# The last pass of an attention and expert feed-forward layer, written out engine by engine

## The diff under test

The loop ends one attention pass earlier (`PASSES = range(LAST)`, with `LAST = 7`), and what stood in its last three passes is written out as a list of calls for each engine. The last pair's second batch has its scores in `ps_b` and `ps_d`, its four units have banks of their own, and the feed-forward part of pair 6 lies in the two score banks. The feed-forward part of pair 7 uses new buffers and the banks `ps_a` and `ps_d`, and all its steps, from the second normalisation on, are done for two tiles at a time. Its guards are computed on VectorE instead of GpSimd. The factors of y for pairs 6 and 7 are also computed in halves. The diff is cut; the new buffers, semaphores and those `end_` functions that are left out repeat the steps of the loop with the index range `half(k)`.

```diff
-STEPS = PAIRS + 4
+LAST = PAIRS - 1
...
-        std2, least2, eps2 = sb("std2", [P, PT]), sb("least2", [P, PT]), sb("eps2", [P, PT])
+        std2, least2, eps2 = sb("std2", [P, PT]), sb("least2", [P, 2, PT]), sb("eps2", [P, 2, PT])
...
+        stats_e, tmp_e = sb("stats_e", [P, PT, 6]), sb("tmp_e", [P, 3, PT])
+        ve_e, std_e, least_e, eps_e = sb("ve_e", [P, PT]), sb("std_e", [P, PT]), sb("least_e", [P, PT]), sb("eps_e", [P, PT])
...
+        last_s, last_bank = (ps_b, ps_d), (ps_c, ps_a, ps_b, ps_d)
+        ps_zl = [z[:, 0:2 * ZW].rearrange("p (t c) -> p t c", t=2) for z in (ps_s1, ps_s0)]
+        ps_ze = [z[:, 0:2 * ZW].rearrange("p (t c) -> p t c", t=2) for z in (ps_a, ps_d)]
+        gated_bank = (ps_b, ps_c)
         ps_z = [z[:, 0:2 * ZW].rearrange("p (t c) -> p t c", t=2) for z in (ps_z0, ps_z1)]
...
-        PASSES = range(PAIRS + 2)
+        def z_of(n, k):
+            return ps_zl[k] if n == LAST - 1 else ps_z[k]
+        def scores_of(n, u):
+            return last_s[u % 2] if n == LAST and u >= 2 else ps_s[u % 2]
+        def unit_of(n, u):
+            return last_bank[u] if n == LAST else unit_bank[u]
+        PASSES = range(LAST)
...
             def factors_z(n):
                 pool.wait_ge(varz, n + 1)
-                pool.tensor_tensor(var_z[:, :], var_z[:, :], eps2[:, :], ALU.add).then_inc(eps_z, 1)
+                if n == LAST - 1:
+                    pool.wait_ge(out_ready, 4 * n)
+                pool.tensor_tensor(var_z[:, :], var_z[:, :], eps2[:, n % 2, :], ALU.add).then_inc(eps_z, 1)
                 pool.wait_ge(eps_z, n + 1)
...
+            def end_factors_y(n, k):
+                pool.wait_ge(vary, 2 * n + k + 1)
+                if n == LAST:
+                    pool.wait_ge(x2_ready, 4 * n)
+                pool.tensor_tensor(rsy[:, half(k)], var_y[:, half(k)], power[:, half(k)], ALU.pow).then_inc(rstdy, 1)
+            def end_deviation(k):
+                pool.wait_ge(var2_e, k + 1)
+                pool.tensor_tensor(std_e[:, half(k)], ve_e[:, half(k)], root[:, half(k)], ALU.pow).then_inc(std_ready_e, 1)
+            def end_inverse_lengths(k):
+                pool.wait_ge(norm_ready_e, k + 1)
+                pool.tensor_tensor(inv_e[:, half(k)], norm_e[:, half(k)], power[:, half(k)], ALU.pow).then_inc(inv_ready_e, 1)
+            def end_factors_z(k):
+                pool.wait_ge(varz_e, k + 1)
+                pool.wait_ge(guards_e, k + 1)
+                pool.tensor_tensor(var_e[:, half(k)], var_e[:, half(k)], eps_e[:, half(k)], ALU.add).then_inc(eps_z_e, 1)
+                pool.wait_ge(eps_z_e, k + 1)
+                pool.tensor_tensor(rsz_e[:, half(k)], var_e[:, half(k)], power[:, half(k)], ALU.pow).then_inc(rstdz_e, 1)
...
+            end_factors_y(LAST - 1, 0)
+            inverse_lengths(LAST - 2)
+            end_factors_y(LAST - 1, 1)
+            deviation(LAST - 1)
+            scaled_guards(LAST - 1)
+            end_factors_y(LAST, 0)
+            end_factors_y(LAST, 1)
+            inverse_lengths(LAST - 1)
+            end_deviation(0)
+            end_deviation(1)
+            factors_z(LAST - 2)
+            end_inverse_lengths(0)
+            end_inverse_lengths(1)
+            factors_z(LAST - 1)
+            end_factors_z(0)
+            end_factors_z(1)
...
             def variance_z(n):
+                if n == LAST - 1:
+                    act.wait_ge(rstdz, n)
                 for t in range(PT):
                     act.wait_ge(z_done, n * 2 + t // 2 + 1)
-                    last = act.activation(sq_z[:, t, :], ps_z[t // 2][:, t % 2, RW:ZW], ACT.Square, scale=E ** -0.5,
+                    last = act.activation(sq_z[:, t, :], z_of(n, t // 2)[:, t % 2, RW:ZW], ACT.Square, scale=E ** -0.5,
                                           accum_out=var_z[:, t:t + 1])
                 last.then_inc(varz, 1)
...
+            def end_x2_copy(k):
+                act.wait_ge(x2t_done_e, k + 1)
+                act.activation(x2t_e[:, half(k), :].rearrange("p t c -> p (t c)"), ps_c[:, 2 * k * P:2 * (k + 1) * P], ACT.Copy).then_inc(x2t_out_e, 1)
+            def end_squares(k):
+                act.wait_ge(route_ready_e, k + 1)
+                act.activation(sq_e[:, half(k), :], route_e[:, half(k), 0:PROJ], ACT.Square).then_inc(squared_e, 1)
+            def end_exps(k):
+                act.wait_ge(logits_ready_e, k + 1)
+                act.activation(expl_e[:, half(k), :], logit_e[:, half(k), :], ACT.Exp).then_inc(exps_ready_e, 1)
+            def end_gated_copy(k):
+                act.wait_ge(dt_done_e, k + 1)
+                act.activation(gated_t_e[:, k, :], gated_bank[k][0:2 * LANE, 0:P], ACT.Copy).then_inc(dt_out_e, 1)
+            def end_variance_z(k):
+                act.wait_ge(z_done_e, k + 1)
+                for t in range(2):
+                    last = act.activation(sqz_e[:, 2 * k + t, :], ps_ze[k][:, t, RW:ZW], ACT.Square, scale=E ** -0.5,
+                                          accum_out=var_e[:, 2 * k + t:2 * k + t + 1])
+                last.then_inc(varz_e, 1)
...
+            squares(LAST - 2)
+            qkt_copy(LAST, 1)
+            exps(LAST, 0)
+            exps(LAST, 1)
+            probs_copy(LAST, 0)
+            variance_y(LAST - 1, 1)
+            exps(LAST, 2)
+            probs_copy(LAST, 1)
+            exps(LAST, 3)
+            probs_copy(LAST, 2)
+            x2_copy(LAST - 1)
+            expert_exps(LAST - 2)
+            probs_copy(LAST, 3)
+            variance_y(LAST, 0)
+            gated_copy(LAST - 2)
+            variance_y(LAST, 1)
+            squares(LAST - 1)
+            end_x2_copy(0)
+            variance_z(LAST - 2)
+            end_x2_copy(1)
+            expert_exps(LAST - 1)
+            end_squares(0)
+            end_squares(1)
+            gated_copy(LAST - 1)
+            end_exps(0)
+            end_exps(1)
+            variance_z(LAST - 1)
+            end_gated_copy(0)
+            end_gated_copy(1)
+            end_variance_z(0)
+            end_variance_z(1)
...
             def residual_y(n, t):
-                dve.wait_ge(rstdy, n + 1)
+                dve.wait_ge(rstdy, n + 1 if n < LAST - 1 else 2 * n - LAST + 2 + t // 2)
...
             def gates(n):
                 dve.wait_ge(route_link, n * 9 + 9)
+                if n == LAST - 1:
+                    dve.wait_ge(dt_done, n)
                 dve.tensor_tensor(gated[:, :, 0:RANK], picked[:, :, :], rank_wide(total), ALU.mult).then_inc(gated_ready, 1)
...
+            def end_stats(k, j):
+                dve.wait_ge(x2_ready, 4 * LAST + 2 * k + j + 1)
+                dve.bn_stats(stats_e[:, 2 * k + j, :], x_all[:, rows(LAST, 2 * k + j)]).then_inc(link_e, 1)
...
+            def end_variance(k):
+                h = half(k)
+                dve.wait_ge(square_e, k + 1)
+                dve.scalar_tensor_tensor(ve_e[:, h], tmp_e[:, 1, h], 1.0 / E, tmp_e[:, 2, h], ALU.mult, ALU.add).then_inc(var2_e, 1)
+            def end_guards(k):
+                h = half(k)
+                dve.wait_ge(var2_e, k + 1)
+                dve.tensor_scalar(least_e[:, h], ve_e[:, h], 1e-24, None, ALU.mult)
+                dve.tensor_scalar(eps_e[:, h], ve_e[:, h], EPS, None, ALU.mult).then_inc(guards_e, 1)
+            def end_bias(k):
+                h = half(k)
+                dve.wait_ge(std_ready_e, k + 1)
+                dve.tensor_tensor(bias_e[:, h, :], bias_b[:, :].unsqueeze(1).to_broadcast([P, 2, RW]),
+                                  std_e[:, h].unsqueeze(2).to_broadcast([P, 2, RW]), ALU.mult).then_inc(scaled_e, 1)
...
+            def end_logits(k):
+                h = half(k)
+                dve.wait_ge(below_ready_e, k + 1)
+                dve.wait_ge(inv_ready_e, k + 1)
+                dve.tensor_tensor(logit_e[:, h, :], below_e[:, h, :], half_wide(inv_e, k), ALU.mult).then_inc(logits_ready_e, 1)
...
+            def end_gates(k):
+                h = half(k)
+                dve.wait_ge(inverted_e, k + 1)
+                dve.wait_ge(picked_ready_e, k + 1)
+                dve.tensor_tensor(gated_e[:, h, 0:RANK], picked_e[:, h, :], half_wide(total_e, k), ALU.mult).then_inc(gated_ready_e, 1)
+            def end_residual_z(t):
+                dve.wait_ge(rstdz_e, t // 2 + 1)
+                dve.scalar_tensor_tensor(x_all[:, rows(LAST, t)], ps_ze[t // 2][:, t % 2, RW:ZW], rsz_e[:, t:t + 1],
+                                         x_all[:, rows(LAST, t)], ALU.mult, ALU.add).then_inc(out_ready, 1)
...
+            add_bias(LAST - 2, 1)
+            top_logit(LAST - 2)
+            row_max(LAST, 0)
+            square_sum(LAST - 2)
+            row_max(LAST, 1)
+            length(LAST - 2)
+            residual_y(LAST - 1, 0)
+            residual_y(LAST - 1, 1)
+            weights_sum(LAST - 1, 3)
+            below_top(LAST - 2)
+            add_head(LAST - 1, 3, 0)
+            add_head(LAST - 1, 3, 1)
+            stats_2(LAST - 1, 0)
+            keys(LAST - 2)
+            row_max(LAST, 2)
```

(253 more changed lines are left out.)

29 lines of the change are left out of this document (19 added, 10 removed).

## The computation

```python
# x: (16, 256, 128) float32, 2 heads of 64, experts of ranks 1, 2, 4, 8
x = x + _layernorm(attention(_layernorm(x)))
x = x + _layernorm(ffn(_layernorm(x)))

# attention: q, k, v from E x E weights with biases; half of each head's q and k is rotated
score = einsum('bhqd,bhkd->bhqk', q, k) / sqrt(64)
out = einsum('bhqk,bhkd->bhqd', softmax(score), v) @ Wo + bo

# ffn: a base product, and for each row the one expert that its router picks
base = x @ W.T
logits = l2norm(x @ Wp.T + bp) @ l2norm(sim) * exp(min(temp, CLAMP_MAX))
lw = softmax(logits); ret = where(arange(4) == argmax(lw), lw, 0)
res = sum over e of ret[e] * ((x @ Wd_e.T) @ Wu_e.T)
return base + res
```

## Where the time went without the edit

| | before |
|---|---|
| median of three runs | 158.54 us |
| the profiled execution's own time | 159.12 us |
| its span in the trace | 157.3 us |
| TensorE matmul busy | 132.0 us (84%) |
| VectorE busy | 130.2 us (83%) |
| ScalarE busy | 111.1 us (71%) |
| GpSimd busy | 85.0 us (54%) |
| granted TensorE clock, 120 to 134 us, 134 to 140, 140 to the end | 1.00, 0.74, 0.50 of full speed |
| chain that ended last, by engine | TensorE 70%, VectorE 13%, ScalarE 7%, GpSimd 4% |

### Profiler output for the unedited kernel

One profiled execution on the slowest core, in us unless ns is written; L12 is line 12 of the kernel. 1 busy time (PEld: TensorE's weight loads), 2 busy tenths in 40 slices (PEclk: granted clock), 3 DMA queues, 4 the chain that ended last, 5 costly groups with the idle time before them and its releaser, 6 DMA issues.

```text
span 157.3 us, 3061 instructions
## 1 busy us (share of the span) xinstructions
PE 132.0 (84%) x882; PEld 107.2 (68%) x882; DVE 130.2 (83%) x552; ACT 111.1 (71%) x372; POOL 85.0 (54%) x143
## 2 busy tenths in 40 slices
PE   0989589999899999999999999999999699157040
PEld 1567468887798788879878987888798488036010
DVE  6888879997979999999899987998888897844602
ACT  3566468969796997899699969997994795240130
POOL 5322527607475958686677758784665424524211
PEclk9999999999999999999999999999999999955555
DMA  4622420000000002000200020010001001001001
GB/s 101 198 80 86 116 67 6 0 0 0 6 0 2 0 0 71 0 0 2 71 2 0 2 69 0 0 67 6 0 2 67 4 0 67 0 0 67 2 0 67
DMA packets 5266, 4.83 MB, mean 31 GB/s; under 512 B 594, under 2 KB 5250, under 8 KB 5250
## 3 DMA queue, kind: packets, MB, share of 16 engines
q1 hardware_dynamic: 5104, 4.51, 9.2%
q10 hardware_dynamic: 146, 0.13, 0.3%
HBM read 2.54 MB, written 2.10 MB: 29 GB/s over the span
## 4 chain that ended last, share of the span: by engine, by line
PE 70%; DVE 13%; ACT 7%; POOL 4%; issue 2%; DMA 2%; POOLq 1%; DVEq 0%; ACTq 0%
PE ps_s L950 10%; PE ps_a L970 8%; PE ps_z L991 7%; PE ps_b L970 5%; PE ps_c L970 5%; PE ps_a L960 4%; PE ps_z L1004 4%; PE ps_b L960 3%; PE ps_s L981 2%; PE ps_c L960 2%; PE ps_s L939 2%; PE ps_d L927 2%; PE ps_d L929 2%; PE ps_d L928 2%; PE ps_b L920 2%
## 5 line engine op out<-in xcount | busy, mean ns | idle before, releaser
L355 ACT ACTIVATE probs<-ps_s,neg_max 128x256 f32<-128x256 f32 x64 | 27.1, 488 | 10.6 <-DVE neg_max L535 10.5
L535 DVE TENSOR_REDUCE neg_max<-ps_s 128x2 f32<-128x512 f32 x32 | 21.7, 682 | 1.1 <-PE ps_s L950 1.1
L950 PE MATMUL ps_s<-qk_t 64*128 64x256 f32 x128 | 18.1, 402 | 1.0 <-ACT probs L355 1.0
L970 PE MATMUL ps_a<-v_all,probs_t 128*128 128x129 f32 x128 | 17.6, 280 | 0.0
L970 PEld LDWEIGHTS ps_a<-v_all,probs_t 128*128 128x128 f32 x128 | 15.6, 191 | 2.3 <-issue 2.3
L991 PE MATMUL ps_z<-w_z,x_t 128*128 128x190 f32 x64 | 13.9, 352 | 2.2 <-DVE x_all L650 2.2
L650 DVE SCALAR_TENSOR_TENSOR x_all<-ps_z,rsz,x_all 128x128 f32<-128x128 f32 x32 | 9.4, 346 | 7.6 <-POOL rsz L263 7.6
L253 POOL TENSOR_TENSOR inv_norm<-norm,power 128x4 f32<-128x4 f32 x8 | 8.1, 1016 | 13.7 <-DVE norm L604 13.7
L950 PEld LDWEIGHTS ps_s<-qk_t 64*128 64x128 f32 x128 | 11.1, 186 | 6.1 <-issue 5.3
L555 DVE SCALAR_TENSOR_TENSOR x_all<-y_all,rsy,x_all 128x128 f32<-128x128 f32 x32 | 14.2, 463 | 1.1 <-POOL rsy L257 1.1
L257 POOL TENSOR_TENSOR rsy<-var_y,power 128x4 f32<-128x4 f32 x8 | 8.5, 1061 | 10.5 <-ACT sq_y L366 10.5
(11 more groups left out here) (255 smaller groups left out, 410.9 us busy)
## 6 DMA issues: line engine op xcount, KB each, us to landing
x_all<-x SPq DMA_DIRECT2D x7, 256.0 KB, 2.7
out<-x_all SPq DMA_DIRECT2D x7, 256.0 KB, 2.1
x_all<-x SPq DMA_DIRECT2D x2, 128.0 KB, 2.8
out<-x_all SPq DMA_DIRECT2D x2, 128.0 KB, 1.7
w_raw<-w_attn ACTq DMA_DIRECT2D x1, 128.0 KB, 2.8
w_raw<-w_attn SPq DMA_DIRECT2D x1, 128.0 KB, 2.9
bo_bp<-vectors SPq DMA_DIRECT2D x1, 80.0 KB, 3.5
ffn_raw<-w_ffn SPq DMA_DIRECT2D x1, 71.5 KB
```

Of the source, the lines that this page charges most:

```text
L355: last = act.activation(probs[:, u, j, :], ps_s[u % 2][:, j * T:(j + 1) * T], ACT.Exp, bias=neg_max[:, u, j:j + 1])
L535: dve.tensor_reduce(neg_max[:, u, :], ps_s[u % 2][:, :].rearrange("p (j k) -> p j k", j=TILES), AX.X, ALU.max, negate=True).then_inc(max_r ...
L950: last = pe.matmul(ps_s[h][:, j * T:(j + 1) * T], qk_t[r, b, 0, j * P:(j + 1) * P], qk_t[r, b, 1, :], start=True, stop=True)
L970: last = pe.matmul(unit_bank[u][:, j * VW:(j + 1) * VW], probs_t[:, u, i, j * P:(j + 1) * P], v_all[:, at:at + VW], start=(i == 0), stop=( ...
```

## Timing with the edit

The kernel now needs 5.4% less time.

| | before | after |
|---|---|---|
| median of four runs | 158.82 us (158.47 to 159.24) | 150.35 us (150.21 to 150.39) |
| ratio after to before, 95% interval | | 0.9457 (0.9437 to 0.9478) |
| span of the profiled execution | 157.3 us | 148.6 us |
| last head's squares start | 134.63 us | 131.71 us |
| last gates of pair 7 start | 149.12 us | 141.32 us |

Up to 118 us the two traces agree within 0.1 us. Behind that, the last head comes 2.9 us earlier and the tail behind it is 16.9 us long instead of 22.7.

A forecast was written before the change was run, and what follows sets the result against it. The prediction took one chain over all engines to bound the last pass. An earlier head (3 us) plus a shorter tail (2.2) gave 5.2 us, 158.5 - 5.2 = 153.3; it predicted 153.4 us, range 151.2 to 156.4.

The forecast's parts named there:

- The attention term: Last attention pass: other banks and pair 6's later projection bring the last head about 3 us forward, 1.0 + 0.6 + 1.45.
- The tail: From last head to end: about 20.5 us, 2.2 less than before; about 13 us to the last half's gates, then 7.5.
- Behind the gates: After the last gates: halved transposes, products and squares save about 1 us, GpSimd's queue gives part back; 7.5 us.
- The clock gives nothing: Tail: no gain from the clock, since TensorE idles there in either kernel.
- The halves: Pair 7's feed-forward part: each half can start when its own rows are ready; on GpSimd a half costs 0.75 against 1.06 us.
- The other side: Tail: fixed orders on VectorE and GpSimd make pair 7 wait behind pairs 5 and 6; 6 us added would give 159.4.

## Afterwards

### Why the prediction was wrong

The main cause of the gain is that pair 7's feed-forward part no longer waits for pair 6's. Before, pair 7's projection started at 142.50 us, 7.9 us behind the last head, when pair 6's result had left the two banks that both used. With the new attention lists and a tail in which pair 7, undivided, still waits for pair 6, the kernel took 158.72 us against 159.02 before: nothing. With pair 7, still undivided, in banks of its own and its steps among pair 6's, it took 152.21: 6.5 us less. And with the rewritten tail alone, halves included, behind the old attention pass, it took 152.10 against 159.03: 6.9 of the 8.5 us. How much of this is the banks and how much the order of the lists no run separates. In the kernel before, pair 7's transposes and their copy also stood behind pair 6's work in the lists; once the copy had ended, at 140.94, the banks held the projection back for 1.6 us more.

**The attention term, 3 us: right as a distance, but no gain by itself.** I forecast that other banks and the later place of pair 6's projection bring the last head forward by 1.0 + 0.6 + 1.45 us, and it came 2.9 us earlier (131.71 against 134.63). That it came so close is partly luck: pair 6's transposes, the 0.6, still stand ahead of the last products, and what went behind them without being counted is the transpose of pair 5's gates and its low-rank products, 0.27 and 0.70 us. I added the distance to the gain of the tail as if an earlier head were worth as much at the end. Before, the chain went from pair 6's projection at 131.26 over the last head's squares at 134.63 and a residual of pair 7 to pair 6's gates at 136.92. In the run with the new attention lists and the old order of the tail, the head was 3.0 us earlier, but pair 6's own routing was close behind it: its gates came at 136.43, and pair 7's projection still started at 142.16 instead of 142.50. Only when that wait is gone does the earlier head count, and then it is worth 152.10 - 150.35, about 1.8 us (the interval leaves 0.9 either way). The tail is 15.5 us behind the old attention pass and 16.9 behind the new one, since pair 5's residuals and pair 6's routing then lie in the stretch behind the head, which VectorE fills.

**The tail, 20.5 us forecast, 16.9 measured: this is the step that failed.** I took 13 us from the last head to the last gates, by adding 6.1 us of GpSimd's powers and VectorE's short steps between them, one behind the other. It was 9.6 us (14.5 before). GpSimd's work in it was sized about right, 5.7 us, but it runs beside VectorE, which is busy for 9.55 us of the 9.80 us to the end of the gates. With one more power of 0.71 us in this stretch, for which GpSimd had about 0.6 us to spare, the time stayed at 150.33; with pair 5's four last residuals, about 1.1 us of VectorE's work, moved out of it, the gates came 0.6 us earlier and the time fell to 149.80. Before, VectorE was busy for 8.4 us of 14.7 and waited 3.4 us until a result of GpSimd came (2.46 of them for pair 6's last factors, with the products and squares ahead of these) and 1.9 us for pair 7's projection; with two pairs and two halves in one list the steps of one cover the waits of the other. So this interleaved tail is costed by the busiest engine's sum, where I added the engines.

**Behind the gates, 7.5 us forecast, 7.3 measured** (8.2 before). The size held. The part that I let GpSimd's queue give back did not show: its factors for pair 6 were done at 142.8, before the first half's squares started at 143.17.

**"The clock gives nothing" did not hold.** TensorE idles in either tail, but it fell to the lower level later: the granted clock was 0.94 from 136 to 137 us and 0.50 from there on before, and after the change 1.00 up to 138. Before, TensorE had no work from 133.4 to 137.2 us; after, the two halves of pair 7's projection keep it at work, with gaps, up to 136.3. Pair 7's projection therefore ran at 1.00 (2.4 GHz) in two times 0.91 us, against 2.90 us at 0.50 (1.2 GHz). In the changed kernel it is off the chain that ended last. With pair 7 undivided the projection started 2.3 us later, took 2.9 us at 0.50 and was on the chain, and VectorE waited 0.62 us for its second part. What the clock is worth in the time no run isolates: of two executions of that kernel one took 151.89 us at a mean granted clock of 0.969 and another 151.82 us at 0.948. The Trainium skill, page "TensorE: Matmul & The Clock Gate", section "What's actually happening", has the clock follow how busy the engine has lately been, at two levels; by that rule, work brought forward next to the dense stretch keeps the fast level, and the traces agree: 0.91 us a half at 133.48, 1.63 us at 135.77.

**The halves** were in the sum as a gain only within the 1 us behind the gates; that each half can start when its own rows are ready had no number. With pair 7 undivided, in its own banks, the kernel took 152.21 us, so they are worth 1.9. The two profiled executions lie 2.5 us apart (152.89 and 150.36); in them the gates come 1.55 us earlier (141.32 against 142.87), and 0.95 us is saved behind them. This is although a half costs VectorE nearly as much as a whole, 0.19 us for the gates of 30 columns against 0.21 for 60. The Trainium skill, page "VectorE: DVE Perf Modes", section "The TRN2 errata — SBUF-src ops pay a fixed extra latency per instruction", says that many small tiles pay that fixed cost each; the two durations agree with it. Halving pays here although the work does not get less: when pair 7 is undivided VectorE has waits (9.1 us busy of 11.3), among them 0.65 us for the whole deviation and 0.62 us for the projection, which also runs at the slower clock then. These two parts were not separated.

**The other side** that I named, three pairs' routing in one fixed order making pair 7 wait, did not come about: VectorE was idle for 0.25 us in all in that stretch, and its timeline lists no wait for another engine there.

### What to carry to other kernels

Before adding two gains, follow the chain of waits once more as it would be with the first gain alone: here the head moved by 3 us and the end did not, since pair 6's routing was close behind it and pair 7 still waited for pair 6's result. Two items of work that share banks in the tail, with their steps one behind the other in the lists, are seen as a wait of the second item's first product for the first item's last result; undoing both was worth 6.5 us here. Once independent chains are interleaved so far that one engine hardly waits, as here, cost the stretch by that engine's sum; moving finished residuals out of its list then gave another 0.55 us.

### What the runs showed of the hardware

GpSimd's power takes 0.70 to 0.80 us on average for 128x2 (one took 0.93) and 1.0 to 1.1 us for 128x4, so two halves cost about 0.4 us more than a whole. VectorE's steps of 128x30 start 0.10 us apart when the one before does not feed them, as at 138.77, 138.88 and 138.98 us in the changed kernel; in the kernel before, a 128x60 step starts 0.13 us after one it does not need and about 0.25 us after one whose result it reads (147.16 behind 146.90). Steps of another pair or half between two dependent ones can use this distance; what it gives of the 1.9 or 6.5 us was not measured.
